# In the messages stage, ScalarE's three copies of a group are placed between the scalings of its tiles

### What does this kernel compute?

```python
alphas = sigmoid(relu(erps @ attn_w1 + attn_b1) @ attn_w2 + attn_b2)
w_rel = (comp @ weight.reshape(B, D_NODE * D_OUT)).reshape(R, D_NODE, D_OUT)   # R = 16, B = 8
srcs_dense = jnp.einsum('nd,rdo->rno', vfts, w_rel)
srcs = alphas[rels] * srcs_dense[rels, src]
vrps = zeros.at[dst].add(srcs)
```

### Which lines change?

Before, ScalarE does the copies to xsT, hotT and coef at the head of a step and then scales the four tiles. Now it scales tile 0 first; the copy to xsT stands behind the scalings of tile 1, the copy to hotT behind those of tile 2, the copy to coef behind those of tile 3. Each copy keeps its waits. The other engines' code is unchanged.

```diff
@@ -1464,33 +1464,36 @@
                 nc.scalar.activation(alpha[:], score[:], ACT.Sigmoid, bias=ab2c[:, 0:1]).then_inc(r_alpha, 1)
 
                 def step(s, m, on):
-                    if on(TURN):
-                        q, b, c = s - TURN, (m - TURN) % 2, (m - TURN) % 4
-                        act.wait_ge(turned, q + 1)
-                        if on(TURN + 4):
-                            act.wait_ge(rel_done, G * (q - 3))
-                        nc.scalar.copy(xsT[:, c, :], xT_p[b][:]).then_inc(xT_ready, 1)
-                        act.wait_ge(turned_hot, q + 1)
-                        if on(TURN + 2):
-                            act.wait_ge(coef_done, q - 1)
-                        nc.scalar.copy(hotT[b][:], hot_p[0:G * R, 0:P]).then_inc(hotT_ready, 1)
-                    if on(COEF):
-                        q, c = s - COEF, (m - COEF) % 4
-                        act.wait_ge(coef_done, q + 1)
-                        if on(COEF + 4):
-                            act.wait_ge(acc, DV * G * (q - 3))
-                        nc.scalar.copy(coef[:, c, :, :], coef_p[:, 0:G * B].rearrange("p (t b) -> p t b", t=G)
-                                       ).then_inc(coef_ready, 1)
-                    if on(REL):
-                        q, c = s - REL, (m - REL) % 4
-                        act.wait_ge(coef_ready, q + 1)
-                        if on(REL + 4):
-                            act.wait_ge(final, 3 * (q - 3))
-                        for t in range(G):
+                    for t in range(G):
+                        if on(REL):
+                            q, c = s - REL, (m - REL) % 4
+                            if t == 0:
+                                act.wait_ge(coef_ready, q + 1)
+                                if on(REL + 4):
+                                    act.wait_ge(final, 3 * (q - 3))
                             act.wait_ge(rel_done, G * q + t + 1)
                             for i in range(DV, B):
                                 nc.scalar.activation(parts[c][:, i - DV, t, :], rel[t % 2][:, i, :], ACT.Copy,
                                                      scale=coef[:, c, t, i:i + 1]).then_inc(scaled, 1)
+                        if on(TURN) and t == 1:
+                            q, b, c = s - TURN, (m - TURN) % 2, (m - TURN) % 4
+                            act.wait_ge(turned, q + 1)
+                            if on(TURN + 4):
+                                act.wait_ge(rel_done, G * (q - 3))
+                            nc.scalar.copy(xsT[:, c, :], xT_p[b][:]).then_inc(xT_ready, 1)
+                        if on(TURN) and t == 2:
+                            q, b = s - TURN, (m - TURN) % 2
+                            act.wait_ge(turned_hot, q + 1)
+                            if on(TURN + 2):
+                                act.wait_ge(coef_done, q - 1)
+                            nc.scalar.copy(hotT[b][:], hot_p[0:G * R, 0:P]).then_inc(hotT_ready, 1)
+                        if on(COEF) and t == 3:
+                            q, c = s - COEF, (m - COEF) % 4
+                            act.wait_ge(coef_done, q + 1)
+                            if on(COEF + 4):
+                                act.wait_ge(acc, DV * G * (q - 3))
+                            nc.scalar.copy(coef[:, c, :, :], coef_p[:, 0:G * B].rearrange("p (t b) -> p t b", t=G)
+                                           ).then_inc(coef_ready, 1)
                 sweep(step, REL)(act)
 
             @block.vector
```

### What did one profiled run look like?

One profiled execution on the slowest core, in us unless ns is written; L12 is line 12 of the kernel. 1 busy time (PEld: TensorE's weight loads), 2 busy tenths in 40 slices (PEclk: granted clock), 3 DMA queues, 4 the chain that ended last, 5 costly groups with the idle time before them and its releaser, 6 DMA issues. The chain is left out here.

```text
span 3705.7 us, 94035 instructions
## 1 busy us (share of the span) xinstructions
PE 3064.9 (83%) x18787; PEld 2423.0 (65%) x18788; DVE 2577.6 (70%) x9547; ACT 2437.7 (66%) x7362; POOL 2462.7 (66%) x2287
## 2 busy tenths in 40 slices
PE   0999999949999994767664766758999999978997
PEld 0888888838888884766664666654444444438997
DVE  4688888843434333777774777766888888868888
ACT  0577777746666663877774777765666666646777
POOL 3766666436666635777756777748888888845665
PEclk9999999979999997888887888878999999989999
DMA  2344444334444435777754555542222222236775
GB/s 56 91 122 117 122 117 115 104 85 139 131 134 133 132 95 140 203 205 197 210 162 113 158 149 154 152 124 63 67 65 66 66 65 68 64 86 181 220 225 165
DMA packets 758592, 468.80 MB, mean 127 GB/s; under 512 B 70627, under 2 KB 726798, under 8 KB 758382
## 3 DMA queue, kind: packets, MB, share of 16 engines
q1 hardware_dynamic: 436526, 208.70, 20.5%
q0 software_dynamic: 63296, 129.40, 12.8%
q10 hardware_dynamic: 258560, 128.39, 12.0%
HBM read 311.03 MB, written 154.25 MB: 126 GB/s over the span
## 5 line engine op out<-in xcount | busy, mean ns | idle before, releaser
L466 PE MATMUL gcn_sums<-gcn_ring,gcn_sel 128*128 x3344 | 521.9, 299 | 237.2 <-DMA gcn_ring<-yz_t,gcn_idx 65.0
L1447 PE MATMUL msg_rel<-msg_relw,msg_xsT 128*128 128x512 f32 x1568 | 704.8, 601 | 4.8 <-DVE msg_odd L1547 4.4
L466 PEld LDWEIGHTS gcn_sums<-gcn_ring,gcn_sel 128*128 128x128 f32 x3344 | 467.5, 209 | 256.9 <-issue 253.5
L1492 ACT ACTIVATE msg_parts<-msg_rel,msg_coef 128x128 f32<-128x128 f32 x1568 | 446.9, 368 | 275.4 <-PE msg_rel L1447 275.4
L1447 PEld LDWEIGHTS msg_rel<-msg_relw,msg_xsT 128*128 128x128 f32 x1568 | 288.3, 190 | 345.0 <-issue 235.4
L404 POOL DMA_INDIRECT gin_ring<-in_x,gin_idx x352 | 390.2, 1109 | 184.7 <-PE gin_sums L470 97.1
L504 DVE TENSOR_TENSOR gcn_sel<-dst_win,gcn_line 128x1024 f32<-128x1024 f32 (+1 forms) x222 | 254.1, 1155 | 330.7 <-PE gcn_sums L466 330.6
L466 PE MATMUL appnp_sums<-appnp_ring,appnp_sel 128*128 x1672 | 305.2, 315 | 189.0 <-DMA appnp_ring<-y_t,appnp_idx 67.5
L404 POOL DMA_INDIRECT gcn_ring<-y_t,gcn_idx x352 | 332.0, 943 | 184.3 <-PE gcn_sums L466 94.4
L404 POOL DMA_INDIRECT msg_xs<-x_t,msg_sidx x352 | 370.4, 1052 | 93.7 <-issue 84.6
L404 POOL DMA_INDIRECT gcn_ring<-yz_t,gcn_idx x352 | 350.3, 995 | 107.3 <-issue 101.8
(11 more groups left out here) (232 smaller groups left out, 7704.9 us busy)
## 6 DMA issues: line engine op xcount, KB each, us to landing
y_t<-gin_yo ACTq DMA_DIRECT2D x98, 256.0 KB, 2.6
gcn_yin<-y_t SPq DMA_DIRECT2D x98, 256.0 KB, 2.8
yz_t<-gcn_yo ACTq DMA_DIRECT2D x98, 256.0 KB, 2.4
gcn_yin<-yz_t SPq DMA_DIRECT2D x98, 256.0 KB, 5.5
gcn_rin<-y_t SPq DMA_DIRECT2D x98, 256.0 KB, 5.5
y_t<-gcn_yo ACTq DMA_DIRECT2D x98, 256.0 KB
appnp_yin<-y_t SPq DMA_DIRECT2D x98, 256.0 KB, 4.5
x_t<-appnp_yo ACTq DMA_DIRECT2D x98, 256.0 KB
```

The source lines that it names most:

```text
L466: ins = nc.tensor.matmul(sums[t], sel[:, i * G + t, :], rows[:, bass.ds(((where[t] + i) & last) * (D + 1), sums[t].shape[-1])], start=(i = ...
L1447: ins = nc.tensor.matmul(rel[t % 2][:, h * B // 2:(h + 1) * B // 2, :].rearrange("p b d -> p (b d)"), xsT[:, c, t * P:(t + 1) * P], relw[: ...
L1492: nc.scalar.activation(parts[c][:, i - DV, t, :], rel[t % 2][:, i, :], ACT.Copy, scale=coef[:, c, t, i:i + 1]).then_inc(scaled, 1)
```

### What were the times without the change?

| what | value |
|---|---|
| median of 3 runs | 3711.07 us (3708.59 to 3711.24) |
| profiled execution, its own time | 3707.36 us |
| profiled execution, its span | 3705.7 us |
| matmul busy over the span | 3064.9 us (83%) |
| stretch 2800 to 3000 us, inside the messages: matmul busy | 199.18 of 200 us |
| the same: VectorE, ScalarE, GpSimd busy | 165.82, 130.99, 163.59 us |
| the same: granted TensorE clock | 1.00 |

### What happened to the run time?

Slower: a run takes 2.2% more time than it did.

The changed kernel took 3789.11 us (median of 4 runs, 3787.23 to 3791.03) against 3709.83 us for the kernel before (median of 4 runs, 3699.97 to 3711.24): a ratio of 1.022, 95% interval 1.02 to 1.0239. It is slower by about 79 us.

What follows compares the result with a forecast made beforehand. The prediction took TensorE to set the pace of the messages. It added 98 groups x 0.93 us, 91 us, to the kernel before and forecast 3802 us, range 3782 to 3824.

Steps and rivals of the forecast that it cites:

- the cause: TensorE's coefficient matmul waits for coef_p, whose copy-out now lies behind tile 3's scalings, after the previous step's last product matmul.
- ScalarE's copies at the head of the step cost nothing before: Head of step: copies end before tile 0 can be scaled; moving them gains at most 1.9 us of waits per 400.
- these two copies cost nothing in their new places: Between tiles: the 0.60 us xsT copy fits ScalarE's 0.58 us idle; the shorter hotT copy ends before its transpose.
- The delay of 0.90 us in a step: Coefficient matmul: its weight load starts at about 2908.00 in place of 2907.10, and the next group's products are equally later.
- The estimate of up to 0.1 us for TensorE's pipeline running empty: At the coefficient matmul's wait: TensorE's pipeline runs empty, adding up to 0.1 us beyond the 0.90 us delay.
- the sum: Whole message stage: 98 groups x 0.93 us is 91 us of added time.
- nothing later in the step gives the delay back: Rest of the step after the coefficient matmul: all else follows the products, so the 0.90 us stays lost.
- The strongest way to the other side: TensorE's transposes cover the coef_p wait; only the removed VectorE waits show, about 3706 us; no separate chance given.

### Why was the prediction right about the cause and too high by 13 us?

**The main cause.** TensorE sets the pace of the messages, and the one PSUM buffer of the coefficients is written by it at the head of every step. The change put ScalarE's copy out of that buffer behind the scalings of the step's last tile, which can't begin before the step's last product has ended. TensorE then stood still for about 0.85 us in each of 96 steps (a step is one pass of the loop, with the products of one group), 82.2 us in all. With this copy alone moved the kernel took 3789.97 us, the full loss; with the other two alone moved 3714.1 us against 3712.21 us before; with all three moved and the coefficient matmul done later in the step 3714.04 us.

**That ScalarE's copies at the head of the step cost nothing before** was right: with the copies to xsT and hotT moved away the time didn't change (ratio 1.0002, interval 0.9992 to 1.0012), nor with all three moved and the coefficient matmul later in the step (1.0003, 0.9992 to 1.0014). The same two runs bear out that these two copies cost nothing in their new places.

**The delay of 0.90 us in a step** was right. It was forecast as four scalings (1.01 us from start to the next instruction), the copy (0.19 to 0.20 us) and 0.12 us until TensorE's weight load. They were 1.02, 0.20 and 0.11 us, and the weight load came 0.90 us later after the start of the scalings than it had (1.33 in place of 0.43). With the coefficient copy two scalings earlier than in the full change the wait was 0.51 us shorter and the kernel took 3743.65 us, which is the same chain again.

**The estimate of up to 0.1 us for TensorE's pipeline running empty**, of which 0.03 us went into the sum, was too high. The products start 0.34 us after the coefficient weight load in both kernels, and the step grew by 0.89 us (7.95 to 8.84), which is no more than the delay of 0.90 us alone. And 96 steps have the wait, not 98. Together: 96 x 0.89 = 85 us where the sum had 91.

**That nothing later in the step gives the delay back** is the step that failed. The kernel before had steps of its own with a stall, and after the change these cost nothing on top of the new pause. In its trace 10 steps, one in eight, took 8.48 us in place of 7.95, four in the beginning took about 8.28 us, and one 9.89 us. After the change the first two kinds all take 8.84 us, like every other step, and the last still takes 9.89 us. So 10 x 0.53 + 4 x 0.34 + 0.89 = 7.6 us of the delay were paid for before, and about 78 us remain, against the 78.5 us measured in the stage. So of the 13 us by which the forecast was too high, about 6 come from the larger sum and 7 from these steps. The trace before pointed to it: the 1.9 us for which the product matmul waited for VectorE, in 400 us of the messages, meant that some steps wait. Counted as idle time of the matmul their stall looks smaller than it is, since only 0.27 us of each 0.53 us stands there.

**What stalls one step in eight before.** A GpSimd addition and a VectorE instruction collide there. The kernel before, timeline at such a step:

```profile
2891.01 3.70 PE L1447 MATMUL msg_rel<-msg_relw,msg_xsT 128*128 128x512 f32 x8
...
2891.46 2.35 POOL L1395 TENSOR_TENSOR msg_parts<-msg_parts 128x1024 f32<-128x1024 f32 x1 [0.39 <-ACT msg_parts L1492]
2891.49 2.41 DVE L1531 TENSOR_TENSOR msg_hot<-typ,iota_row 128x64 f32<-128x64 f32 x1
...
2893.03 1.14 ACT L1492 ACTIVATE msg_parts<-msg_rel,msg_coef 128x128 f32<-128x128 f32 x4 [0.96 <-PE msg_rel L1447]
2893.82 0.34 DVE L1543 TENSOR_SCALAR msg_even<-msg_rel,msg_coef 128x128 f32<-128x128 f32 x1
...
2894.98 0.70 PE L1447 MATMUL msg_rel<-msg_relw,msg_xsT 128*128 128x512 f32 x1 [0.27 <-DVE msg_odd L1547]
```

VectorE's one-hot compare, 0.21 us elsewhere, starts 0.03 us behind GpSimd's addition and lasts until that is over. ScalarE scales tile 0 from 2893.03 on, VectorE only from 2893.82, and TensorE's product of tile 2, which writes the buffer of tile 0, is late. The kernel after has the same collision:

```profile
2719.08 2.34 POOL L1395 TENSOR_TENSOR msg_parts<-msg_parts 128x1024 f32<-128x1024 f32 x1 [0.39 <-ACT msg_parts L1476]
2719.11 2.39 DVE L1534 TENSOR_TENSOR msg_hot<-typ,iota_row 128x64 f32<-128x64 f32 x1
2719.22 0.38 PE L1437 MATMUL msg_coef_p<-msg_table,msg_hotT 64*128 64x32 f32 x2 [0.85 <-ACT msg_coef L1495]
2719.52 7.13 PE L1447 MATMUL msg_rel<-msg_relw,msg_xsT 128*128 128x512 f32 x16
...
2721.55 1.14 ACT L1476 ACTIVATE msg_parts<-msg_rel,msg_coef 128x128 f32<-128x128 f32 x4 [2.47 <-PE msg_rel L1447]
```

The compare ends at 2721.50, and tile 0 is ready to be scaled at 2721.55, as ScalarE's row shows: the products start later and the collision fits in front of them. The link to the 8.48 us steps is read from the traces: the compare lies beside the addition for 2.4 us 10 times, and 10 steps take 8.48 us, before the change, with only the copies to xsT and hotT moved, and with the coefficient matmul done later in the step. With the coefficient copy two scalings earlier no compare was held up, as it started just ahead of the addition, and no step took 8.48 us; all from the eighth of the 96 on took 8.32 us:

```profile
2909.94 0.23 DVE L1540 TENSOR_TENSOR msg_hot<-typ,iota_row 128x64 f32<-128x64 f32 x1
2910.00 2.37 POOL L1395 TENSOR_TENSOR msg_parts<-msg_parts 128x1024 f32<-128x1024 f32 x1 [0.48 <-ACT msg_parts L1487]
```

That kernel also has the pause of 0.34 us, so the collision wasn't taken away by itself in any run.

The four steps of about 8.28 us show a collision of the same kind in the kernel before:

```profile
2544.30 7.46 PE L1447 MATMUL msg_rel<-msg_relw,msg_xsT 128*128 128x512 f32 x16
...
2547.43 1.25 DVE L1563 TENSOR_TENSOR msg_mo<-msg_even,msg_odd 128x512 f32<-128x512 f32 x1
```

VectorE's addition to mo, 0.68 us elsewhere, starts within a GpSimd addition that ends at 2548.13 and takes 1.25 us; VectorE scales the next tile late, and the products take 7.46 us in place of 7.13. After the change none of these four additions is held up. In the step of 9.89 us VectorE stands still for 3.54 us, waiting for nothing that the profile shows, and TensorE's products wait 1.67 us for it; after the change they wait 0.78 us, 0.89 us less.

**The strongest way to the other side**, that TensorE's transposes cover the wait on the coefficient buffer, was wrong: the transposes ended at 2903.94 and the buffer came free at 2904.65.

A second buffer for the coefficients should take the wait away too; no run has one. The stage already holds eight PSUM tiles' worth of 512 fp32 columns: two for the transposes, one for the one-hot, one for the coefficients, of which they use 32 columns, and four for the products. The Trainium skill, "PSUM — Partial Sum Buffer", section "PSUM bank collisions raise a hardware error", says to guard PSUM with semaphores by bank and quadrant and not by address, so by that rule the free columns beside the coefficients are no second buffer. No run here shows that.

### What carries over to other kernels?

The price of moving a copy out of PSUM is not read at the engine that copies but at the one that wants the buffer back: find its next write, and ask which work has to end before the copy in its new place. Here a 0.20 us copy on an engine that idles a third of the time cost 79 us, since it was put behind work that starts when TensorE's last matmul ends, and TensorE asks for the buffer right after; two larger copies cost nothing. The transposes alternate between two buffers, and the one-hot's single buffer is copied out a tile earlier: that copy ended at 2902.99, and TensorE's weight load for the next write of the buffer came at 2903.56. And when a delay is added to every step, look for the steps that already wait: here their stalls didn't add to the new pause, which took about 8 us off the loss.

### What did the runs show of the hardware that was not expected?

A VectorE instruction of 0.21 us took 2.37 to 2.41 us when it started 0.02 to 0.05 us behind a GpSimd addition of 2.35 us, 10 times in the stage before and 10 times in the stage after. The Trainium skill, "SBUF — State Buffer", section "SBUF: two separate sides", states that VectorE, in an operation with two SBUF inputs, and GpSimd, in one that reads SBUF, share a pair of ports as an exclusive lock: the one that starts first holds it for the whole instruction. The trace agrees: the compare has the two SBUF inputs typ and iota_row, GpSimd adds within parts, and the compare ends 0.07 to 0.09 us after the addition. Four of VectorE's additions to mo before the change started 1.61 to 1.67 us into a GpSimd addition, took 1.25 to 1.31 us and ended 0.55 us after it; in the steady loop they fall outside and take 0.68 us.

GpSimd's gather instructions grew longer though nothing in them had changed: a mean of 1055 ns before and 1258 ns after in the same window, up to 1.42 us for one in place of 1.33. In the trace after, the 45 that ran beside none of VectorE's additions to mo took 0.95 or 0.96 us and the 133 with 0.4 us or more beside one took 1.26 to 1.42 us; but before the change many with as much beside them stayed at 0.95 us. They are off the path (GpSimd was busy 166.69 of 200 us), and what makes them longer wasn't tested.
